# Both attention stages written out for all 64 pairs of images, and one of five gamma products of the patch embedding moved to ScalarE

**Trace summary.** How to read it: one execution, slowest core, us unless ns; L and a number is a source line. 1 busy time by engine, 2 the same in 40 slices (tenths; PEclk the granted TensorE clock), 3 DMA queues, 4 the chain that set the end, 5 groups by cost and what they waited for, 6 DMA issues and landing times. The chain is left out here.

```text
span 3367.7 us, 97686 instructions
## 1 busy us (share of the span) xinstructions
PE 2759.2 (82%) x33498; PEld 1808.2 (54%) x33499; DVE 2055.3 (61%) x3997; ACT 1589.2 (47%) x2515; POOL 1699.6 (50%) x2918
## 2 busy tenths in 40 slices
PE   4995787787787777773899999999999996488887
PEld 2442444444444444442566666666666664477776
DVE  8995767676666667672455555555555554355554
ACT  3332655565555555561455444544544552244443
POOL 4873666666666666662234444444444446333333
PEclk8997989898889889895899999999999997799999
DMA  5220444444444444452012222121212223455654
GB/s 242 107 84 26 141 136 134 137 138 128 131 139 135 125 139 136 131 143 60 23 49 64 61 59 66 59 61 58 66 58 61 65 65 97 125 178 180 179 177 146
DMA packets 227226, 362.58 MB, mean 108 GB/s; under 512 B 66480, under 2 KB 132144, under 8 KB 225712
## 3 DMA queue, kind: packets, MB, share of 16 engines
q1 hardware_dynamic: 210480, 308.29, 30.9%
q0 software_dynamic: 15232, 37.98, 3.1%
q10 hardware_dynamic: 1152, 11.08, 0.8%
HBM read 299.40 MB, written 46.57 MB: 103 GB/s over the span
## 5 line engine op out<-in xcount | busy, mean ns | idle before, releaser
L892 POOL TENSOR_TENSOR lsh_scr<-lsh_scr,lsh_nmb 128x507 f32<-128x507 f32 x512 | 586.7, 1178 | 278.4 <-DMA lsh_nmb<-maxima 269.4
L1409 DVE TENSOR_REDUCE att_nmx<-att_s 128x6 f32<-128x1014 f32 x256 | 311.4, 1217 | 338.6 <-PE att_s L1146 338.1
L792 DVE SCALAR_TENSOR_TENSOR lsh_scr<-lsh_fac,lsh_s 128x2028 f32<-128x2028 bf16 x128 | 290.2, 2267 | 182.6 <-PE lsh_s L580 182.6
L1315 ACT ACTIVATE att_prob<-att_s 128x1014 f32<-128x1014 f32 x256 | 260.0, 1016 | 207.3 <-PE att_s L1146 205.5
L1584 POOL DMA_INDIRECT t_sorted<-att_rows,att_dest x192 | 191.9, 999 | 276.4 <-DVE att_dest L1512 233.7
L711 ACT ACTIVATE lsh_scr<-lsh_scr 128x1014 f32<-128x1014 f32 x256 | 267.1, 1043 | 122.3 <-POOL lsh_scr L892 121.9
L1741 POOL DMA_INDIRECT out<-moe_ys,moe_ids x176 | 169.9, 965 | 298.2 <-DVE moe_ys L1841 297.5
L800 DVE TENSOR_REDUCE lsh_nm<-lsh_scr 128x12 f32<-128x2028 f32 x128 | 290.2, 2268 | 9.1
L727 ACT ACTIVATE lsh_fac<-lsh_s,lsh_col 128x2028 bf16<-128x2028 f32 x128 | 248.9, 1944 | 6.7 <-PE lsh_s L580 4.9
L1141 PE MATMUL att_s<-att_kp,att_qp 32*128 32x169 f32 x2048 | 224.2, 338 | 26.8 <-issue 20.9
L217 PE MATMUL tok_pst<-tok_xg,tok_w 128*128 128x384 f32 (+1 forms) x520 | 202.6, 534 | 51.7 <-DMA tok_w<-in_wtok 29.1
(11 more groups left out here) (259 smaller groups left out, 6595.0 us busy)
## 6 DMA issues: line engine op xcount, KB each, us to landing
lsh_nmb<-maxima SPq DMA_DIRECT2D x128, 676.0 KB, 4.7
moe_w<-in_w SPq DMA_DIRECT2D x176, 256.0 KB, 3.0
lsh_nmb<-maxima SPq DMA_DIRECT2D x256, 169.0 KB, 5.0
moe_xs<-t_sorted SPq DMA_DIRECT2D x176, 129.0 KB
att_rb<-reciprocals SPq DMA_DIRECT2D x64, 338.0 KB
tok_blk<-in_xblk SPq DMA_DIRECT2D x14, 896.0 KB, 5.7
hT<-in_ximg ACTq DMA_DIRECT2D x8, 1352.0 KB, 12.2
tok_pat<-in_xpatch SPq DMA_DIRECT2D x13, 832.0 KB, 7.3
```

The costliest lines, as they stand in the source:

```text
L792: nc.vector.scalar_tensor_tensor(scr[s.mod(1, 2)][im][:], fac[:], 30.0, ps_s[:, :, 0:3 * T], ALU.add, ALU.mult).then_inc(sem("stt"), 1)
L892: nc.gpsimd.tensor_tensor(v, v, nmb[im][:, :, j, :], ALU.add).then_inc(sem("sub"), 1)
L1315: fn(prob[im][:, j:j + 2, :], ps_s[:, j:j + 2, 0:3 * T], ACT.Exp, scale=scale).then_inc(sem("exp"), 1)
L1409: nc.vector.tensor_reduce(nmx[im][:, :, 32 * j + D:32 * j + D + 33:32].rearrange("p x j -> p j x"), ps_s[:, j:j + 2, 0:3 * T].rearrange("p ...
```

**Starting point.**

- median of 3 runs: 3388.64 us (3376.48 to 3394.75)
- profiled execution, its own time: 3369.88 us
- span of the profiled execution: 3367.7 us
- busy over the span: PE 82%, PEld 54%, DVE 61%, ACT 47%, POOL 50%
- 85 to 170 us (patch embedding), 85 us: PE 78.25, DVE 83.68, ACT 29.66, POOL 68.20 us busy, clock 1.00
- 600 to 800 us (first attention), 200 us: PE 153.80, DVE 132.32, ACT 114.02, POOL 126.73 us busy, clock 0.89
- 2000 to 2200 us (second attention), 200 us: PE 193.91, DVE 111.58, ACT 97.72, POOL 86.81 us busy, clock 0.97
- instruction fetch: queues q8 and q14: 277 and 85 packets, 4.54 and 0.70 MB

**Reference program.**

```python
def tok(x, gamma, beta, W, b):          # x: (128, 2, 104, 104)
    lu, ru, ld, rd = _shifts(x)          # x shifted by 4 pixels to each corner
    concat = jnp.concatenate((x, lu, ru, ld, rd), axis=1)
    normed = (concat - mean) * jax.lax.rsqrt(var + EPS)      # mean, var per image
    normed = normed * gamma[None] + beta[None]
    y = conv(normed, W, window_strides=(8, 8))               # 13 x 13 = 169 tokens of 128
    return y.reshape(B, E, -1).transpose(0, 2, 1)

h = tok(x, ...)
h = h + lsh_attention(layernorm(h), ...)     # 8 heads, 169 x 169 scores, softmax, bucket term
h = h + ffn(layernorm(h), ...)               # attention, layernorm, top-1 of 8 experts
```

**Modification.**

`steps` writes the looped steps out: each is a `Step(i, i, 0)`, whose `it` is 0 and not None, so every value is a constant and the same waits as in the loop are left out. In the patch embedding ScalarE makes the product of source 0 (the patch itself) for the groups that were VectorE's, token by token, with gamma as the scale of an activation; VectorE makes the four others. ScalarE's corrections run three groups behind its products in its order of work. Waits of TensorE and of the loads are adapted to the new semaphore `by_act`.

```diff
--- before.py
+++ after.py
@@ -157,7 +157,7 @@
 
         def scaled(g, pool):
 
-            return sum(SRC for k in range(g) if on_pool(k) == pool)
+            return sum(SRC if pool else SRC - 1 for k in range(g) if on_pool(k) == pool)
 
         def where(g):
 
@@ -168,7 +168,7 @@
             i, j0, m = where(g)
             return ap[:, :, i * GRID + j0:i * GRID + j0 + m]
 
-        def scale(eng, ops, g, made):
+        def inputs(eng, g):
 
             i, j0, m = where(g)
             if i == 0:
@@ -177,9 +177,16 @@
                 eng.wait_ge(sem(f"row{(i - 1) % NPT}"), 32 * ((i - 1) // NPT + 1))
             eng.wait_ge(sem(f"row{i % NPT}"), 32 * (i // NPT + 1))
             after(eng, sem("done"), g - NX + 1)
+
+        def scale(eng, ops, g, made):
+
+            inputs(eng, g)
+            i, j0, m = where(g)
             top, low = blk[i % NBL], blk[(i + 1) % NBL]
             t0 = i * GRID + j0
             for s, (x, j) in enumerate(((pat[i % NPT], j0), (low, j0), (low, j0 + 1), (top, j0), (top, j0 + 1))):
+                if s == 0 and not on_pool(g):
+                    continue
                 out = xg[g % NX][:, s, 0:m * IMG].rearrange("p (j b) -> p j b", b=IMG)
                 by = gam_sb[:, s, t0:t0 + m].rearrange("p (j o) -> p j o", o=1).broadcast_to([128, m, IMG])
                 ops.tensor_tensor(out, x[:, j:j + m, :], by, ALU.mult).then_inc(sem(made), 1)
@@ -192,6 +199,8 @@
                     after(sp, sem("by_pool"), scaled(last, True))
                     hold(sp, sem("pass"))
                     after(sp, sem("by_dve"), scaled(last, False))
+                    hold(sp, sem("pass"))
+                    after(sp, sem("by_act"), scaled(last, False) // (SRC - 1))
                     sp.dma_start(blk[(i + 1) % NBL][:], xblk[:, i + 1]).then_inc(sem(f"row{i % NPT}"), 16)
                     sp.dma_start(pat[i % NPT][:], xpatch[:, i]).then_inc(sem(f"row{i % NPT}"), 16)
 
@@ -210,10 +219,13 @@
                 def group(g):
                     i, j0, m = where(g)
                     after(pe, sem("evac"), g - NB + 1)
-                    before = scaled(g, on_pool(g))
+                    before = scaled(g, on_pool(g)) - (0 if on_pool(g) else 1)
                     acc = pst[g % NB][:, 0:m * IMG]
                     for s in range(SRC):
-                        pe.wait_ge(sem("by_pool" if on_pool(g) else "by_dve"), before + s + 1)
+                        if s == 0 and not on_pool(g):
+                            pe.wait_ge(sem("by_act"), scaled(g, False) // (SRC - 1) + 1)
+                        else:
+                            pe.wait_ge(sem("by_pool" if on_pool(g) else "by_dve"), before + s + 1)
                         last = nc.tensor.matmul(acc, w_sb[:, s, :], xg[g % NX][:, s, 0:m * IMG], start=s == 0,
                                                 stop=s == SRC - 1)
                     last.then_inc(sem("done"), 1)
@@ -245,7 +257,19 @@
                     act.wait_ge(sem("rows"), max(2, 4 * c))
                     nc.scalar.activation(xi[:, c, :], xi[:, c, :], ACT.Square, bias=st[:, 4:5]).then_inc(sem("sq"), 1)
                 act.wait_ge(sem("ready"), 4)
-                for g in range(NG):
+                act.wait_ge(sem("gam"), 16)
+                for k in range(NG + EV):
+                    if k < NG and not on_pool(k):
+                        inputs(act, k)
+                        i, j0, m = where(k)
+                        for j in range(j0, j0 + m):
+                            t = i * GRID + j
+                            last = nc.scalar.activation(xg[k % NX][:, 0, (j - j0) * IMG:(j - j0 + 1) * IMG],
+                                                        pat[i % NPT][:, j, :], ACT.Copy, scale=gam_sb[:, 0, t:t + 1])
+                        last.then_inc(sem("by_act"), 1)
+                    if k < EV:
+                        continue
+                    g = k - EV
                     i, j0, m = where(g)
                     after(act, sem("add"), g - NR + 1)
                     for j in range(m):
@@ -386,9 +410,8 @@
     count = (PAIRS - lead - loop0) // Step.UNROLL
     for i in range(-lead, loop0):
         step(Step(i, i))
-    with eng.Fori(0, count) as it:
-        for k in range(Step.UNROLL):
-            step(Step(it * Step.UNROLL + (loop0 + k), loop0 + k, it))
+    for i in range(loop0, loop0 + count * Step.UNROLL):
+        step(Step(i, i, 0))
     for i in range(loop0 + count * Step.UNROLL, PAIRS + lag):
         step(Step(i, i))
```

**Predicted.** It took TensorE's dependent chain to bound both attention stages and VectorE the patch embedding; 36 + 20 + 3 + 22 = 81 us off 3388.64 gave 3308 us, range 3275 to 3342.

**Outcome.** Run time went down by 3.3%.

The kernel with the change took 3269.19 us (median of 4 runs, 3265.61 to 3275.75), the kernel before beside it 3382.56 us (3371.3 to 3394.75, 4 runs): ratio 0.9666, 95% interval 0.9625 to 0.9708. It is 113 us faster, and 6 us faster than the lower end of the forecast range.

What follows compares the result with a forecast made beforehand.

Steps and rivals of the forecast that it cites:

- First attention, 36 us for the turns: First attention's loop: without jumps back, 36 us of TensorE's 37.9 us idle over 8 turns comes off.
- Second attention, 20 us: Second attention's loop: without jumps back, 20 us of TensorE's 20.9 us idle over 9 waits comes off.
- TensorE's idle time at the turns is what the turns cost: Both attention stages: TensorE is in the dependent chain, so its idle turns delay everything behind; 36 and 20 us.
- Register values, 3 us: Attention loops: register arithmetic in front of waits goes away, 3 us off.
- Patch embedding, 22 us: Patch embedding, VectorE the limit: it gives up 28.2 us of per-token products, of which 22 us counted as gain.
- the 6.2 allowed for their meeting GpSimd's: Patch embedding: a wait for GpSimd that another VectorE product will then meet, so 22 us counted of 28.2.
- the fear about ScalarE's order of work: Patch embedding: ScalarE's order, product before correction, may cost some us at the start; no exact size given.
- The feared side: Attention stages: never-repeated code must be fetched throughout, 1.3 us per 102 steps, 133 us more, about 3440 us; slower 0.04.

**Why the prediction was right in its direction and half of its mechanism, and too small.**

The forecast was 3308 us with a range of 3275 to 3342, as a sum of 81 us off the kernel before: 36 for the turns (the jumps back) of the first attention's loop, 20 for those of the second, 3 for register values, 22 for the patch embedding. Measured were 3269 us, 113 us under the kernel before.

**The main cause.** Of the 98 us between the two traces 82 lie in the attention stages, and there mostly in the places where the loop jumped back. At a jump TensorE's queue stood still and left it idle (about 3 us each in the second attention, up to 5.6 in the first), while the other engines' jumps took under 0.1 us. With the steps written out and nothing else changed the kernel was 88 us faster. With the changed kernel made to idle on TensorE at the same steps for about the same time (63.5 us in all, 58.8 in the kernel before), with no jump in it, 82 us came back, from 3269.2 to 3351.4 us. So nearly all of the loop's price is TensorE's gap and what the gap sets off: in the second attention, a clock at the lower level behind it.

**First attention, 36 us for the turns: nearly right.** That stage gained 38 to 42 us. In the kernel with gaps put back in place of the jumps, each microsecond of gap made the stage 0.92 us longer, so the 37.9 us of the old turns cost 35. The reading that TensorE is in the chain that sets the pace of a step, although it is busy only 77% of the time there, was right.

**Second attention, 20 us: mis-sized by half.** The step that failed is "TensorE's idle time at the turns is what the turns cost". The sum left out the clock behind the turns. The 48 formerly looped steps gained 46.7 us: TensorE's idle time fell by 24.0 us, near the forecast, and the busy time of the same matmuls by 22.7 us, which the sum had put at nothing. In the kernel before the granted clock had lain at the lower level (1.2 GHz) after each gap for 3.4 or 10.2 us, 51 us over seven turns, in a stretch where TensorE is busy 96% of the time: at half the clock up to half of that, 25 us, is lost. Gaps of 22.0 us in all, made without any jump, made these 48 steps 42.3 us longer. The stage as a whole gained 40 us, since it lost 7 in two steps near its start. The hint was in the profile of the kernel before: a clock of 0.97 in a stage in which TensorE hardly rests but at the turns. The missing 0.03 of the 912 us of the looped steps, counted twice because the lower level is half, are some 55 us at the lower level. The Trainium skill, "TensorE: Matmul & The Clock Gate", Part 1, tells of the two levels and that idleness brings the clock to the lower one; the trace agrees (0.53 of the clock granted in the 3.5 us behind the gap at 1870 us).

**Register values, 3 us: right in the second attention, too small in the first.** With 48 steps in a loop of two rounds, register values kept and one jump left, the steps of the second attention took 0.07 us longer, 3 us in all. In the first attention 6 to 10 us are left for them, of a size with that stage's own scatter of 8 us. With 48 steps in that loop TensorE was idle there for 201.5 us and written out for 198.2, but busy 16 us longer at a clock of 0.91 against 0.93; whether the register values did that was not shown.

**Patch embedding, 22 us: 5.5 too much.** ScalarE's product alone made the kernel 16 us faster (3363.65 against 3379.64), and that stage 16.4 us shorter. VectorE did shed 28.2 us. Its other products took 2.5 us more in all, less than the 6.2 allowed for their meeting GpSimd's. The rest is idle time of VectorE, which the sum had put at nothing: 8.9 us more than before, much of it at the start. There the fear about ScalarE's order of work came true: its first product, for the ninth group, started at 91.5 us, behind a correction that had waited 5.2 us for an addition of GpSimd. TensorE waited 3.6 us for that product, and VectorE then 4.4 us for the ninth group's matmuls. Once going, the steps fit: ScalarE's piece took 386 ns, not the 483 reckoned, and ScalarE still sat idle for 79 us.

**The feared side did not come.** Longer code cost nothing that shows: the instruction queues brought 5.06 MB instead of 5.24, and the written-out steps of the second attention took 18.02 us, the looped ones away from a turn 18.05 or 18.13. The forecast had read this off the steps that were already written out before the loop.

**The rest of the distance.** The step from 81 us forecast to 98 in the traces is the two attention stages (82.3 against 59 with the register values, +23), the embedding (-5.5) and what lies between and behind them (-0.9). Another 15 us are scatter: the profiled execution of the kernel before was 12.7 us faster than its median and that of the kernel after 2.5 us slower, so the difference of the traces understates the timed one. And the forecast counted from 3388.64 us, where the same kernel took 3382.56 beside the new one.

**Left open.** Why the jump stops TensorE's queue alone. The Trainium skill, "Runtime: NRT & Kernel Launch", section "Instruction fetch mechanics", says that a taken branch whose target is not in the fetch window forces a fetch before execution goes on. The trace shows the queue's branch taking 4.1 us (median of 17) on TensorE and 0.04 to 0.06 us on the others, and much the same with 24 steps in the loop; that the wait is a fetch was argued, not shown. Also open is what holds the clock down at the start of the second attention: one step there took 22.2 us and not 16, in the kernel after and in the one with the written-out steps alone, because the clock was 0.50 throughout it and not 0.82 to 0.84; the five other traces have it at 16, two of them with the same instructions in that stage up to there.

**What to carry to other kernels.**

A loop's turn is to be priced on the engine whose queue stands still, and then by what the gap does: on a TensorE that was otherwise kept busy, a 3 us gap cost 6 us, since the clock stayed at its lower level for some time behind it. A granted clock a few hundredths under 1.00 in a stage where TensorE seems always busy is a reason to look for such gaps; here they stood in the waits with no releaser ("issue"), 8 and 9 of them for 8 and 7 turns. Moving work from a full engine to an idle one can give back less than its busy time when the receiving engine runs its list in a fixed order and has a wait ahead of the new work: here it was 16.4 of 28.2 us.

**What the runs showed of the hardware.**

- A jump back took 4.1 us of TensorE's queue (median of 17 branches, two of which fall through; up to 5.7) and 0.04 to 0.06 us of each other queue (medians). With a body four times as long it took up to 4.1 us, and under 0.08 on the others.
- A gap on TensorE of 3 us, made with semaphore increments, brings the clock to the lower level behind it just as a jump does (0.97 over the loop part in both): 22.0 us of gaps made 42.3 us. A gap of 10.9 us cost 12.5 to 15 us: what comes on top of the idle time is no larger there.
- Semaphore increments on TensorE's queue are recorded as 51 ns each, but 80 of them held the engine for about 12 us (10.9 idle), some 150 ns each by that.
- ScalarE's copy of 128x128 with a scale per partition took 386 ns, its form with a scale and a bias per partition 481.
